# A graph-attention layer on one core: eight short conditional parts in place of two copies of the aggregation

## The chip, the core and the metric

The kernel runs on one core of a Trainium2 chip. The metric is the device time of one execution in microseconds, as the median of several runs. Engines are named as in the profile: PE is TensorE (PEld its weight loads, PEq and PEldq what its sequencer does itself, such as register work and branches), DVE is VectorE, ACT is ScalarE, POOL is GpSimd, SP is SyncE, from whose queue the transfers are issued.

## What is computed

For each of 32 batches, with x of 512 x 1024 and adj of 512 x 512 whole numbers:

```
Wh  = x @ W                                   # 512 x 1024, 16 heads of 64
e   = leaky_relu(Wh . a1 + Wh . a2)           # one value per row and head
att = softmax(where(adj == 0, -9e15, e)) * adj
h'  = att @ Wh                                # per head
out = layernorm(x + elu(h'))
```

In a row, att has one value for all neighbours, so h' is adj @ Wh with each row and head scaled afterwards. The setup draws adj as 0 or 1.

## The kernel before

Work goes batch by batch; a batch has T = 4 tiles of 128 rows, the inner dimension of the first product has K = 8 blocks of 128, and the 1024 columns are two halves of 512. Batch 0 and batch 31 stand in the program by themselves, batches 1 to 30 in a loop over 15 turns with two batches each (`over_batches`, L169 to L175; `Fori` at L172). Every engine has its own such program, and the engines order themselves by semaphores.

**Products.** To keep precision, each 32-bit operand is split into a high part that TensorE multiplies and a low part, the rest. ACT makes the high parts, DVE the low ones. A product x @ W takes three multiplications per block: high by high, low by high, high by low (`product`, L279 to L281). A batch has 4 x 2 x 8 x 3 = 192 of them. Each Wh half is then evicted and split again (L441 on ACT, L520 on DVE), and a copy times a_sum goes into the attention scores (L524).

**Aggregation.** `aggregate` (L303 to L320) computes adj @ Wh in eight halves g, in the order of `HP_ORDER` (L163): row tile t and column half h, each in one of four banks `hp_ps`. A half adds up over four tiles j. With adj's high part alone a j has two multiplications (by Wh_high, L316, and Wh_low, L318), with its low part as well four. Whether the low part is needed depends on the data: DVE counts rows with values too large for the high part alone, the counts are moved into one row by a transfer (L252), reduced by DVE to `wide_count` (L639), and TensorE's sequencer reads that number into a register (L343). It then branches (L345): `aggregate` stands there twice in the program, once with both parts (128 multiplications), once behind Else with the high part alone (64).

**What orders TensorE.** The next half into a bank waits until DVE has scaled the half that was there (`z_ready`, L307; DVE's L580). Halves of row tile 0 wait for each Wh_low half (L313). The last product waits for `wide_count_ready` (L339), and the branch carries the wait for `adjT_low_ready` (L344). All that stands in order in one instruction stream: its sequencer prepares each wait, passes multiplications and weight loads on to the engine, and executes register work and branches itself. The instructions come to the core by an instruction queue of the DMA (q8 in the profile).

Of the kernel before, what the change touches and what calls it, by code (L numbers as in the profile page):

```python
# [5 lines left out]
P = 128  # L6
# [16 lines left out]
def gat_layer(nc, x, xT, adj, adjT, W, a, out):  # L23
# [3 lines left out]
    T, K, D, N, H, F = 4, 8, 1024, 512, 16, 64  # L27
# [3 lines left out]
    with ExitStack() as ctx:  # L31
        def sb(name, shape, dt=F32):
            return ctx.enter_context(nc.sbuf_tensor(name, shape, dt))

        def psum(name, shape):
            return ctx.enter_context(nc.psum_tensor(name, shape, F32))
# [9 lines left out]
        Wh_high = sb("Wh_high", [P, T, D], F32R)  # L46
        Wh_low = sb("Wh_low", [P, T, D], F32R)
        adjT_raw = sb("adjT_raw", [P, T, N], I32)
        adjT_high = sb("adjT_high", [P, T, N], F32R)
        adjT_low = sb("adjT_low", [P, T, N], F32R)  # L50
# [39 lines left out]
        hp_ps = [psum(f"hp_ps{g}", [P, BANK]) for g in range(4)]  # L90
# [6 lines left out]
        def split_place(n):  # L97
            if n == 2:
                return [w[:, T - 1, :].rearrange("p (k i) -> p k i", k=K) for w in (Wh_high, Wh_low)]
            return [w[:, n % 2, :, :] for w in (xT_high, xT_low)]  # L100

        def Wh_bank(n, h):

            return hp_ps[h] if n == 2 else Wh_ps[n % 2][h]
# [64 lines left out]
        def over_batches(batch):  # L169

            batch(0, True, False)
            with ctx_engine[0].Fori(0, B // 2 - 1) as turn:  # L172
                batch(2 * turn + 1, False, False)
                batch(2 * turn + 2, False, False)
            batch(B - 1, False, True)  # L175
# [94 lines left out]
        @block.tensor  # L270
        def _(pe):
            ctx_engine[0] = pe

            def product(n, t, k, h):

                high, low = (w[:, k, :] for w in split_place(n if n in (0, 1, 2) else 4 + t))
                cols = slice(h * BANK, (h + 1) * BANK)
                to = Wh_bank(n if n == 2 else 4 + t, h)[:]
                nc.tensor.matmul(to, high, W_high[:, k, cols], start=(k == 0), stop=False)  # L279
                nc.tensor.matmul(to, low, W_high[:, k, cols], start=False, stop=False)  # L280
                return nc.tensor.matmul(to, high, W_low[:, k, cols], start=False, stop=(k == K - 1))  # L281

            def first_products():

                for k in range(K):
                    for t in range(2):
                        piece = 2 * (k // PIECE) + t + 1
                        high, low = xT_high[:, t, k, :], xT_low[:, t, k, :]
                        halves = [(Wh_ps[t][h][:], slice(h * BANK, (h + 1) * BANK)) for h in range(HALVES)]
                        pe.wait_ge(piece_high, piece)  # L290
                        for h, (to, cols) in enumerate(halves):
                            pe.wait_ge(W_high_ready, h + 1 if k == 0 else k + 2)
                            nc.tensor.matmul(to, high, W_high[:, k, cols], start=(k == 0), stop=False)  # L293
                        pe.wait_ge(piece_low, piece)
                        for h, (to, cols) in enumerate(halves):
                            nc.tensor.matmul(to, low, W_high[:, k, cols], start=False, stop=False)  # L296
                        for h, (to, cols) in enumerate(halves):
                            pe.wait_ge(W_low_ready, h + 1 if k == 0 else k + 2)
                            done = nc.tensor.matmul(to, high, W_low[:, k, cols], start=False, stop=(k == K - 1))  # L299
                            if k == K - 1:  # L300
                                done.then_inc(Wh_done, 1)

            def aggregate(b, first, adj_parts):  # L303
                for g, (t, h) in enumerate(HP_ORDER):
                    cols = slice(h * BANK, (h + 1) * BANK)
                    if not first or g >= 4:
                        pe.wait_ge(z_ready, 8 * b + g - 3)  # L307
                    elif g < 2:

                        pe.wait_ge(Wh_a_ready, 2 * 2 + g + 1)  # L310
                    for j in range(T):
                        if t == 0:
                            pe.wait_ge(Wh_low_ready, 2 * (T * b + j) + h + 1)  # L313
                        for part in adj_parts:
                            weights = part[:, j, t * P:(t + 1) * P]
                            nc.tensor.matmul(hp_ps[g % 4][:], weights, Wh_high[:, j, cols],  # L316
                                             start=(j == 0 and part is adjT_high), stop=False)
                            done = nc.tensor.matmul(hp_ps[g % 4][:], weights, Wh_low[:, j, cols], start=False,  # L318
                                                    stop=(j == T - 1 and part is adj_parts[-1]))
                    done.then_inc(hp_done, 1)  # L320


            pe.wait_ge(warm_ready, 1)
            for i in range(9):
                nc.tensor.matmul(hp_ps[3][:], warm[:, 0:P], warm[:], start=True, stop=True)

            def batch(b, first, last):
                if first:
                    first_products()
                for t in range(2 if first else 0, T):  # L330
                    n = T * b + t
                    pe.wait_ge(xT_low_ready, n - 1)
                    for h in range(HALVES):
                        if not (first and t == 2):

                            pe.wait_ge(Wh_a_ready, 2 * (n - 2) + h + 1)
                        for k in range(K):
                            if t == T - 1 and h == 1 and k == K - 1:
                                pe.wait_ge(wide_count_ready, b + 1)  # L339
                            done = product(t if first else None, t, k, h)  # L340
                        done.then_inc(Wh_done, 1)

                wide = pe.value_load(wide_count[0:1, 0:1], min_val=0, max_val=N)  # L343
                pe.wait_ge(adjT_low_ready, T * b + T)  # L344
                with pe.If(wide > 0):  # L345
                    aggregate(b, first, (adjT_high, adjT_low))
                with pe.Else():
                    aggregate(b, first, (adjT_high,))

            over_batches(batch)  # L350

        @block.scalar
# [428 lines left out]
```

## Time and profile before

| | |
|---|---|
| median of 3 runs | 1885.88 us (1884.92 to 1887.4) |
| the profiled execution | 1887.61 us, its span 1885.8 us |
| mean granted TensorE clock | 0.995 |
| TensorE busy | 1866.1 us, 99% of the span, 8201 multiplications |
| VectorE, ScalarE, GpSimd busy | 76%, 53%, 16% |

The span runs from the first to the last instruction in the profile; the device time holds some 2 us around it. Multiplications are pipelined, so the next starts before the one before has ended: what one costs is read from start to start.

### The profile page before, as it was taken

How to read it: one execution, taken by the hardware profiler on the slowest of the kernel's cores; microseconds unless marked ns; L12 is line 12 of the kernel's file. 1: busy time of each engine (PE TensorE's matmuls, PEld its weight loads, DVE VectorE, ACT ScalarE, POOL GpSimd, SP SyncE). 2: the span in 40 equal slices, each digit the busy share in tenths (PEclk: the TensorE clock that was granted, in tenths of full speed). 3: DMA queues.
4: the chain of work that ended last, by engine and by line, in shares of the span. 5: the costliest groups of instructions: out<-in, count | busy, mean ns of one | idle time of the engine just before them, and what ended most of it. 6: DMA issues, size and time to landing. Idle time of an engine off the chain costs nothing.

```text
span 1885.8 us, 28643 instructions
## 1 busy us (share of the span) xinstructions
PE 1866.1 (99%) x8201; PEld 1542.3 (82%) x8201; DVE 1426.2 (76%) x2748; ACT 1000.5 (53%) x1487; POOL 300.6 (16%) x1033
## 2 busy tenths in 40 slices
PE   9999999999999999999999999999999999999996
PEld 7878888888888888888888888888888888888885
DVE  7767777787777777777777778777777777777777
ACT  5545555445554455554555544555445555455554
POOL 0111111111111111111111111111111111111111
PEclk9999999999999999999999999999999999999998
DMA  8334543444444444444454444444444544444422
GB/s 307 123 119 145 167 150 133 133 131 164 156 133 133 147 144 169 138 133 137 145 167 150 133 133 131 164 156 133 132 148 144 169 138 135 136 145 167 150 95 79
DMA packets 99237, 274.01 MB, mean 145 GB/s; under 512 B 15120, under 2 KB 16144, under 8 KB 99088
## 3 DMA queue, kind: packets, MB, share of 16 engines
q1 hardware_dynamic: 99216, 273.74, 44.0%
q8 instruction: 12, 0.20, 0.0%
q14 instruction: 9, 0.07, 0.0%
HBM read 206.57 MB, written 67.11 MB: 145 GB/s over the span
## 4 chain that ended last, share of the span: by engine, by line
PE 98%; ACT 0%; POOL 0%; DVE 0%; DMA 0%; issue 0%; DVEq 0%; SPq 0%
PE Wh_ps L281 24%; PE Wh_ps L279 24%; PE Wh_ps L280 24%; PE hp_ps L316 12%; PE hp_ps L318 12%; PE Wh_ps L293 0%; PE Wh_ps L296 0%; PE Wh_ps L299 0%; DMA z<-in_W 0%; PE hp_ps L281 0%; PE hp_ps L280 0%; PE hp_ps L279 0%; POOL rstd L732 0%; ACT e_buf L370 0%; DVE z L580 0%
## 5 line engine op out<-in xcount | busy, mean ns | idle before, releaser
L279 PE MATMUL Wh_ps<-W_high,xT_high 128*128 128x512 f32 x2000 | 778.0, 389 | 0.0
L280 PE MATMUL Wh_ps<-W_high,xT_low 128*128 128x512 f32 x2000 | 778.0, 389 | 0.0
L281 PE MATMUL Wh_ps<-W_low,xT_high 128*128 128x512 f32 x2000 | 778.0, 389 | 0.0
L520 DVE TENSOR_TENSOR Wh_low<-Wh_ps,Wh_high 128x512 fp32r<-128x512 f32 x254 | 174.4, 687 | 350.1 <-ACT Wh_high L441 350.1
L281 PEld LDWEIGHTS Wh_ps<-W_low,xT_high 128*128 128x128 f32 x2000 | 375.5, 188 | 77.9
L280 PEld LDWEIGHTS Wh_ps<-W_high,xT_low 128*128 128x128 f32 x2000 | 375.5, 188 | 77.8
L279 PEld LDWEIGHTS Wh_ps<-W_high,xT_high 128*128 128x128 f32 x2000 | 375.5, 188 | 77.8
L441 ACT ACTIVATE Wh_high<-Wh_ps 128x512 fp32r<-128x512 f32 x254 | 151.2, 596 | 485.7 <-PE Wh_ps L281 484.2
L316 PE MATMUL hp_ps<-Wh_high,adjT_high 128*128 128x512 f32 x1024 | 400.2, 391 | 3.0 <-issue 3.0
L318 PE MATMUL hp_ps<-Wh_low,adjT_high 128*128 128x512 f32 x1024 | 400.0, 391 | 0.0
L316 PEld LDWEIGHTS hp_ps<-Wh_high,adjT_high 128*128 128x128 f32 x1024 | 193.4, 189 | 43.6 <-issue 3.4
L318 PEld LDWEIGHTS hp_ps<-Wh_low,adjT_high 128*128 128x128 f32 x1024 | 193.3, 189 | 40.2
L580 DVE TENSOR_TENSOR z<-hp_ps,att_scale 128x512 f32<-128x512 f32 x256 | 176.4, 689 | 35.2 <-PE hp_ps L318 31.4
L730 POOL TENSOR_TENSOR rstd<-var,eps 128x1 f32<-128x1 f32 x128 | 24.2, 189 | 964.3 <-ACT e_buf L370 964.3
L524 DVE TENSOR_TENSOR Wh_a<-Wh_ps,a_sum 128x512 f32<-128x512 f32 x254 | 172.4, 679 | 0.0
L505 DVE SCALAR_TENSOR_TENSOR e_buf<-e_buf,x_row 128x1024 f32<-128x1024 f32 x126 | 153.7, 1220 | 12.9 <-ACT e_buf L366 12.9
L370 ACT ACTIVATE e_buf<-z,bias 128x1024 f32<-128x1024 f32 x126 | 143.5, 1139 | 36.6 <-DVE bias L513 36.6
L529 DVE TENSOR_REDUCE head_sum<-Wh_a 128x16 f32<-128x1024 f32 x128 | 155.8, 1217 | 3.3
L510 DVE SCALAR_TENSOR_TENSOR z<-z,e_buf 128x1024 f32<-128x1024 f32 x126 | 154.0, 1222 | 3.2
L375 ACT ACTIVATE z<-z,shift,rstd 128x1024 f32<-128x1024 f32 x125 | 153.9, 1231 | 0.8 <-POOL shift L737 0.8
L381 ACT ACTIVATE prob<-expo 128x96 f32<-128x96 f32 x64 | 16.5, 258 | 259.3 <-DVE expo L552 259.3
L486 DVE TENSOR_TENSOR xT_low<-xT_raw,xT_high 128x1024 fp32r<-128x1024 f32 x125 | 152.0, 1216 | 0.0
(90 smaller groups left out, 1402.7 us busy)
## 6 DMA issues: line engine op xcount, KB each, us to landing
x_row<-in_x SPq DMA_DIRECT2D x128, 512.0 KB, 3.3
out<-z SPq DMA_DIRECT2D x127, 512.0 KB, 2.9
xT_raw<-in_xT SPq DMA_DIRECT2D x126, 512.0 KB, 4.4
adj_row<-in_adj SPq DMA_DIRECT2D x128, 256.0 KB, 2.6
adjT_raw<-in_adjT SPq DMA_DIRECT2D x128, 256.0 KB, 2.8
x_row<-in_W SPq DMA_DIRECT2D x4, 512.0 KB, 7.7
z<-in_W SPq DMA_DIRECT2D x3, 512.0 KB, 6.5
xT_raw<-in_xT SPq DMA_DIRECT2D x8, 128.0 KB, 6.4
```

Of the source, the lines that this page charges most:

```text
L279: nc.tensor.matmul(to, high, W_high[:, k, cols], start=(k == 0), stop=False)
L280: nc.tensor.matmul(to, low, W_high[:, k, cols], start=False, stop=False)
L281: return nc.tensor.matmul(to, high, W_low[:, k, cols], start=False, stop=(k == K - 1))
L316: nc.tensor.matmul(hp_ps[g % 4][:], weights, Wh_high[:, j, cols], start=(j == 0 and part is adjT_high), stop=False)
L318: done = nc.tensor.matmul(hp_ps[g % 4][:], weights, Wh_low[:, j, cols], start=False, stop=(j == T - 1 and part is adj_parts[-1]))
L375: nc.scalar.activation(z[:, t, :], z[:, t, :], ACT.Identity, bias=shift[:, t:t + 1], scale=rstd[:, t:t + 1]).then_inc(norm_ready, 1)
L505: nc.vector.scalar_tensor_tensor(place[t], place[t], -1.0, x_row[:, t, :], ALU.add, ALU.add).then_inc(residual_ready, 1)
L510: nc.vector.scalar_tensor_tensor(z[:, t, :], z[:, t, :], 0.0, place[t], ALU.max, ALU.add, accum_out=row_sum[:, t:t + 1]).then_inc(y_ready, 1)
L520: nc.vector.tensor_tensor(Wh_low[:, t, cols], bank, Wh_high[:, t, cols].bitcast(F32), ALU.subtract).then_inc(Wh_low_ready, 1)
L524: nc.vector.tensor_tensor(Wh_a[:, cols], bank, a_sum[:, cols], ALU.mult).then_inc(Wh_a_ready, 1)
L529: nc.vector.tensor_reduce(head_sum[:, t, :], Wh_a[:].rearrange("p (h f) -> p h f", f=F), AX.X, ALU.add).then_inc(head_sum_ready, 1)
L580: nc.vector.tensor_tensor(z[:, t, h * BANK:(h + 1) * BANK].rearrange("p (a f) -> p a f", f=F), hp_ps[g % 4][:].rearrange("p (a f) -> p a f ...
```

## The change

`aggregate` stands in the program once and takes the register `wide`. It always runs the 64 multiplications with adj's high part. In each of the eight halves, ahead of the last of them, there is a conditional part with the half's eight multiplications by adj's low part, which the sequencer jumps over where `wide` is 0. The branch and Else around `aggregate` are gone; the wait for `adjT_low_ready` stands ahead of it.

```diff
-            def aggregate(b, first, adj_parts):
+            def aggregate(b, first, wide):
                 for g, (t, h) in enumerate(HP_ORDER):
                     cols = slice(h * BANK, (h + 1) * BANK)
+                    rows = slice(t * P, (t + 1) * P)
+                    to = hp_ps[g % 4][:]
                     if not first or g >= 4:
                         pe.wait_ge(z_ready, 8 * b + g - 3)
...
                     for j in range(T):
                         if t == 0:
                             pe.wait_ge(Wh_low_ready, 2 * (T * b + j) + h + 1)
-                        for part in adj_parts:
-                            weights = part[:, j, t * P:(t + 1) * P]
-                            nc.tensor.matmul(hp_ps[g % 4][:], weights, Wh_high[:, j, cols],
-                                             start=(j == 0 and part is adjT_high), stop=False)
-                            done = nc.tensor.matmul(hp_ps[g % 4][:], weights, Wh_low[:, j, cols], start=False,
-                                                    stop=(j == T - 1 and part is adj_parts[-1]))
+                        nc.tensor.matmul(to, adjT_high[:, j, rows], Wh_high[:, j, cols], start=(j == 0), stop=False)
+                        if j == T - 1:
+                            with pe.If(wide > 0):
+                                for i in range(T):
+                                    for part in (Wh_high, Wh_low):
+                                        nc.tensor.matmul(to, adjT_low[:, i, rows], part[:, i, cols],
+                                                         start=False, stop=False)
+                        done = nc.tensor.matmul(to, adjT_high[:, j, rows], Wh_low[:, j, cols],
+                                                start=False, stop=(j == T - 1))
                     done.then_inc(hp_done, 1)
...
                 wide = pe.value_load(wide_count[0:1, 0:1], min_val=0, max_val=N)
                 pe.wait_ge(adjT_low_ready, T * b + T)
-                with pe.If(wide > 0):
-                    aggregate(b, first, (adjT_high, adjT_low))
-                with pe.Else():
-                    aggregate(b, first, (adjT_high,))
+                aggregate(b, first, wide)
```

## Rows read from the trace of the kernel before

**Rows 1.** The page: busy us and instructions; the chain's shares; a group of L316.

```profile
PE 1866.1 (99%) x8201; PEld 1542.3 (82%) x8201; DVE 1426.2 (76%) x2748; ACT 1000.5 (53%) x1487; POOL 300.6 (16%) x1033
...
PE 98%; ACT 0%; POOL 0%; DVE 0%; DMA 0%; issue 0%; DVEq 0%; SPq 0%
...
L316 PE MATMUL hp_ps<-Wh_high,adjT_high 128*128 128x512 f32 x1024 | 400.2, 391 | 3.0 <-issue 3.0
```

**Rows 2.** Busy time by stretch (us:us, length, engines, granted clock, DMA share, GB/s).

```profile
core 0: us, PE busy (x) PEld busy (x) DVE busy (x) ACT busy (x) POOL busy (x), PEclk, DMA share, GB/s
20.00:109.30 89.30, 89.30 (x395) 73.94 (x395) 69.17 (x133) 42.76 (x69) 13.45 (x48) 1.00 0.57 196
109.30:112.10 2.80, 0.46 (x3) 0.04 (x1) 1.29 (x2) 1.54 (x2) 0.00 (x0) 1.00 0.59 192
112.20:118.90 6.70, 6.11 (x15) 4.79 (x15) 1.82 (x2) 0.00 (x0) 0.00 (x0) 0.50 0.02 5
...
173.80:289.85 116.05, 116.05 (x513) 96.13 (x512) 88.25 (x170) 62.07 (x92) 18.66 (x64) 1.00 0.44 145
```

**Rows 3.** Waits of PE: line and releaser, us in total, times, longest.

```profile
PE hp_ps L316 <- issue: 3.0, 1, 3.0
```

**Rows 4.** Timeline of PE around 110 us and its last multiplication: start, duration, what.

```profile
109.37 0.39 PE L281 MATMUL Wh_ps<-W_low,xT_high 128*128 128x512 f32 x1
112.79 0.77 PE L316 MATMUL hp_ps<-Wh_high,adjT_high 128*128 128x512 f32 x1 [3.03 <-issue]
...
119.40 0.39 PE L316 MATMUL hp_ps<-Wh_high,adjT_high 128*128 128x512 f32 x1
...
1870.86 0.39 PE L318 MATMUL hp_ps<-Wh_low,adjT_high 128*128 128x512 f32 x1
```

**Rows 5.** Branch L345: ns min/median/max, first and last start; whole run, 100-120, 200-1800 us.

```profile
L345 PEldq COMPARE_BRANCH  x32: 216/216/4278, 49.9 to 1853.6; - x32
...
L345 PEldq COMPARE_BRANCH  x1: 4278/4278/4278, 108.2 to 108.2; - x1
...
L345 PEldq COMPARE_BRANCH  x28: 216/216/224, 230.3 to 1796.8; - x28
```

**Rows 6.** DMA queues (packets, MB, share of 16 engines): whole run; 136-140; 166-167 us.

```profile
q8 instruction: 12, 0.20, 0.0%
...
q8 instruction: 1, 0.02, 1.5%
...
q8 instruction: 1, 0.02, 6.0%
```

**Rows 7.** The instruction queue in 80 to 81 and in 109 to 111.5 us.

```profile
q8 instruction: 1, 0.02, 6.2%
...
q8 instruction: 1, 0.02, 4.3%
```

**Rows 8.** DMA queues: in 54 to 55 us, and in 184 to 1809 us.

```profile
q8 instruction: 1, 0.02, 5.8%
...
q1 hardware_dynamic: 84672, 234.93, 44.1%
```

**Rows 9.** Sequencer work: L339 in 104-106, L343 in 100-112, DVE's L639, L313 in 112-114 us.

```profile
L339 PEldq ALU_OP  x1: 32/32/32, 104.9 to 104.9; - x1
...
L343 PEldq TENSOR_LOAD <-wide_count x1: 310/310/310, 107.5 to 107.5; - x1
...
107.17 0.27 DVE L639 TENSOR_REDUCE wide_count<-wide_flat 1x1 int32<-1x128 f32 x1
...
L313 PEldq EVENT_SEMAPHORE  x2: 51/51/51, 112.7 to 113.3; - x2
```

**Rows 10.** Timeline of DVE and PE in a later batch of the loop.

```profile
345.42 0.67 DVE L520 TENSOR_TENSOR Wh_low<-Wh_ps,Wh_high 128x512 fp32r<-128x512 f32 x1
...
347.88 0.39 PE L316 MATMUL hp_ps<-Wh_high,adjT_high 128*128 128x512 f32 x1
...
348.71 0.69 DVE L520 TENSOR_TENSOR Wh_low<-Wh_ps,Wh_high 128x512 fp32r<-128x512 f32 x1 [2.02 <-ACT Wh_high L441]
```

## The prediction

> **What bounds the kernel now.** I first read the page's busy shares and its chain of work that ended last. TensorE is busy 99% of the span, and the chain is TensorE for 98% [rows 1]. The reader should see that a microsecond leaves this kernel only where TensorE stands still or runs at the lower clock. So I looked next for both. A full turn of the loop (two batches) has none: 116.05 us of 116.05 us busy at a granted clock of 1.00 [rows 2]. It holds 512 multiplications, so one costs 116.05 / 512 = 0.2267 us from start to start. (The 389 ns that the page gives as one's duration overlaps the next and is not used.)
>
> The table of waits then names, behind the start-up, one single place where TensorE sat idle: 3.0 us ahead of L316, with "issue" as its releaser [rows 3]. "Issue" means that no semaphore held it: the instructions were not there. The timeline puts this at 109.37 to 112.79 us, where the aggregation of batch 1, the first batch inside the loop, begins. What follows is slow as well: from 112.2 to 118.9 us 15 multiplications take 6.70 us, 0.45 each, and the granted clock is 0.50, which is 1.2 GHz of 2.4 [rows 2]; before it fell, the engine had done nothing since the end of the work that began at 109.37.
>
> Why were there no instructions? TensorE's sequencer has one branch per batch at L345, which jumps over the whole wide copy of the aggregation to the narrow copy behind Else. adj holds only 0 and 1, so its low parts are zero and all 32 batches take that jump: L316 has 1024 executions, 32 x 32 [rows 1], and the wide copy would have twice as many. The branch takes 216 ns as a median, but 4278 ns once, at 108.2 us [rows 5]. Meanwhile, between 109 and 111.5 us, a packet of the instruction queue is under way (4.3% of 16 engines over 2.5 us, 1.7 us of one engine) [rows 7]. So the jump of batch 1 went to code that was not on the core, and the sequencer waited for it.
>
> **Why that jump and not the others.** The instruction queue brought 12 packets, 0.20 MB, about 16 KB each [rows 6]. Where the code runs straight they come some 28 us apart (one between 136 and 140, one between 166 and 167 us) [rows 6]; 28 / 0.2267 is 123 multiplications, or with their weight loads about 246 instructions, and some register work. So a packet holds about 250 instructions, and the next one comes while the one before it is executed, as the absence of idle time shows. The wide copy is 8 x 4 x 2 x 2 = 128 multiplications, 256 instructions and some waits, so its jump skips slightly more than one packet: from most places of a packet it lands in the next one, but from a packet's last few instructions in the second next, which nobody has asked for. The transfer before the jump of batch 1 came between 80 and 81 us [rows 7], when the sequencer entered the packet ahead of the transferred one; by 108.2 us it had gone on for 28 us and stood near that packet's end. That is an inference from these times, but it explains why one jump in 32 stalls. After the first turn no instruction packet comes from 184 to 1809 us (the table has a row of q1 alone) [rows 8], so the loop body stays on the core, and all 28 jumps there take 216 to 224 ns [rows 5].
>
> **The change, part by part.**
>
> 1. The long jump goes. What it cost, from the starts in [rows 4]: from 109.37 to 119.40 us there are 17 steps in 10.03 us; at the normal pace they take 17 x 0.2267 = 3.85. The excess is **6.18 us**. Of this the gap itself is 112.79 - 109.37 - 0.23 = 3.19, and the low clock behind it 2.99. Nothing takes it up later, since TensorE is never idle again before its last multiplication and its work sets the end.
>
> 2. Eight branches per batch come, 256 in all, each jumping over 8 multiplications, 16 instructions, about a fifteenth of a packet. Its target is in the same packet or in the next. I cost a fetch for them at nothing; the cover is the sequential loading that already hides every other packet. In an aggregated stretch the sequencer passes one packet's worth in some seven halves, 7 x 8 x 0.2267 = 12.7 us, against 4.3 us for the one fetch that was not asked for ahead.
>
> 3. The 256 branches themselves. The bounds of one are 0 and its full 216 ns [rows 5] on TensorE's path: 0 to 55.3 us. Below nothing is excluded, for outside the stall there is no idle time to win. I take 0, by the nearest row: the turn in [rows 2] contains two such branches and has no idle time. What hides it is the sequencer's lead. At L339 it computes, at 104.9 us [rows 9], the wait for the third last multiplication of the products, which starts at 109.37 - 2 x 0.2267 = 108.92 [rows 4]: 4.0 us or 17 multiplications ahead. The lead shrinks at one place, the value load at L343, which in batch 1 starts at 107.5, once the reduction at L639 has delivered the count (107.17 + 0.27) [rows 9]. Now the branch follows in 0.75 us with 1.3 us of work left; after the change it comes seven multiplications (1.6 us of work) later, so the cover grows. Per half the sequencer then needs: two halves were issued in 0.6 us after the stall, from the first to the second event wait of L313 (112.7 to 113.3) [rows 9], so 0.3 us, plus 0.22 for the branch and at most some 0.2 for new thresholds; against 8 x 0.2267 = 1.81 us of TensorE's work. Without this cover it would be the 55.3 us above.
>
> 4. Waits ahead of the new branches. In halves 0 and 2 a branch stands only one multiplication behind the wait for Wh_low of the last tile. Behind that wait are queued the branch, the last multiplication and the following halves, and DVE waits for these. In the batch from 347.88 us on, that tile's halves are ready at 345.42 + 0.67 = 346.09 and 348.71 + 0.69 = 349.40; TensorE wants them at 347.88 + 6 x 0.2267 = 349.24 and 347.88 + 22 x 0.2267 = 352.87 [rows 10]. That is 3.2 and 3.5 us early, some fifteen branches' worth. The bank waits (z_ready) stand seven multiplications ahead of a branch, whose 1.6 us cover it whenever they end. The wait for adjT_low moves from the branch to an instruction of its own or the first weight load, 51 ns as the waits of L313 [rows 9], hidden by the same lead.
>
> 5. Multiplications, their number, banks and weight loads stay. No DMA issue and no other engine is touched. The tail, from the last multiplication's start at 1870.86 to 1885.8, stays [rows 4].
>
> The Trainium skill, "Runtime: NRT & Kernel Launch", section "Instruction fetch mechanics", has a rule for this: TensorE's store holds 2048 instructions, loaded ahead in sequence in blocks of 256, and a taken branch whose target is not loaded waits for a fetch. The packet size, the 4278 ns [rows 5 to 7] and the turns without packets [rows 8] agree: by it the loop body, now at least 2 x 2 x (192 + 128 + 64) = 1536 instructions and then 2 x 2 x (192 + 128) = 1280, fits both times, and the sum is the same. What it says against the change is weighed at rival B.
>
> **The sum.** -6.18 + 0 + 0. The profiled execution took 1887.61 us around a span of 1885.8, and would take 1881.4. It lies 1.73 us over the median of the runs, 1885.88; I take the same amount off that: **1879.7 us**, a ratio of 0.9967.
>
> **The rivals.**
>
> A. The gap is in every run, but the low clock behind it is not. In the trace the clock fell between 112.1 and 112.2 us [rows 2], only 0.6 us before TensorE resumed; work that had resumed before the fall would have begun at 1.00. The runs before spread over 2.5 us, which fits. Then the median loses 3.19 alone: 1882.7. Against it: nothing else shows what moved those runs.
>
> B. Taken branches stop the loading ahead, and packet borders inside aggregated stretches now stall on first passage. This is the case on the slower side. First passages are batches 0, 1, 2 and 31; such a stretch is about 286 instructions long with what is skipped, some 1.1 packets, so 4 or 5 borders at up to 6.18 each: -6.18 + 4.5 x 6.18 = +21.6, 1907. It decides from the second stalled border on; one gives back the gain exactly. Against it: after batch 0's taken branch at 49.9 us [rows 5] a packet came at 54 to 55 us all the same [rows 8], inside the aggregation, and TensorE was busy for all of 89.30 us there [rows 2]. (The Trainium skill's section named above says that branching breaks sequential prefetch, and that kernels prefer unrolling where they can; the packet at 54 us speaks against that here.)
>
> C. The branch empties the sequencer's lead each time: 256 x 0.216 = 55.3, 1935. Against it stand the 31 other branches of L345 without idle time [rows 3, 5].
>
> D. The stall only moves, since some page of code is met cold anyhow: 1885.9.
>
> **How the numbers follow.** My forecast 0.66, A 0.16, D 0.09, B 0.06, C 0.03. 0.2% is 3.8 us, about what a measurement of this kernel can tell from no change: the line is 1882.1. Faster: the forecast's 0.66 and a quarter of A, 0.70. Slower: B and C, 0.09. Within: the rest, 0.21. The range takes the forecast with the runs' spread (1878.0) and A with its spread (to 1884.2); this leaves out D, B and C, 0.18.
>
> **What would show it.** In the profile after: no TensorE idle ahead of the aggregation, no stretch at clock 0.50 near 110 us, branches of some 216 ns at their new line, 256 of them, none of microseconds; a whole turn still 116.05 us; 11 or 12 instruction packets. Wrong would be: a branch of over 1 us with an idle TensorE, a turn longer than 116.05 us, or a last multiplication not some 6 us earlier than 1870.86.

## The result and the profile after

The changed kernel takes 1880.45 us (median of 9 runs, 1880.08 to 1883.32) against 1886.31 before (9 runs, 1884.92 to 1887.4): 5.86 us less, a ratio of 0.9969 (95% interval 0.9961 to 0.9978, so the gain is small but clear of the scatter). Forecast were 1879.7 and 0.9967. The profiled execution took 1880.95 us with a span of 1879.1, where before it was 1887.61 and 1885.8.

The page of the changed kernel, busy times and the shares of the chain that ended last, against [rows 1]:

```profile
PE 1861.4 (99%) x8201; PEld 1539.0 (82%) x8201; DVE 1426.7 (76%) x2748; ACT 1002.9 (53%) x1487; POOL 300.7 (16%) x1033
...
q8 instruction: 10, 0.16, 0.0%
...
PE 98%; ACT 0%; POOL 0%; DMA 0%; DVE 0%; issue 0%; SPq 0%; DVEq 0%
```

The counts of every engine are the same, and so is what bounds the kernel. The instruction queue brought 10 packets where it brought 12 [rows 6]. Nothing in these lines shows where the 6 us went; the timeline of TensorE around 110 us does (start, duration, what):

```profile
108.82 0.39 PE L281 MATMUL Wh_ps<-W_low,xT_high 128*128 128x512 f32 x1
109.04 0.39 PE L317 MATMUL hp_ps<-Wh_high,adjT_high 128*128 128x512 f32 x1
...
112.67 0.39 PE L317 MATMUL hp_ps<-Wh_high,adjT_high 128*128 128x512 f32 x1
...
1864.12 0.39 PE L324 MATMUL hp_ps<-Wh_low,adjT_high 128*128 128x512 f32 x1
```

The first line is batch 1's last product, and the next multiplication follows 0.22 us later. In [rows 4] it followed after 3.42. The same 17 steps as there, to the third line, now take 112.67 - 108.82 = 3.85 us instead of 10.03: **6.18 us** less. The rest of the difference in the last multiplication's start, 1870.86 - 1864.12 = 6.74, is the 0.55 by which the product line stood earlier already (108.82 against 109.37). It comes from a start-up that differs between executions: batch 0's last product, ahead of the first aggregation, was 0.55 earlier as well (50.79 against 51.34).

The stretches around the same work as in [rows 2] (us:us, length, busy times and counts of PE, PEld, DVE, ACT, POOL, granted clock, DMA share, GB/s), and all executions of the new branch (ns min/median/max, first and last start):

```profile
103.00:120.00 17.00, 17.00 (x77) 14.08 (x76) 13.11 (x36) 7.82 (x10) 0.00 (x0) 1.00 0.24 80
120.00:168.10 48.10, 48.10 (x214) 39.85 (x213) 35.21 (x66) 26.01 (x41) 9.33 (x32) 1.00 0.52 173
168.10:284.15 116.05, 116.05 (x514) 96.12 (x513) 88.27 (x171) 62.21 (x93) 18.64 (x64) 1.00 0.44 145
```

```profile
L319 PEldq COMPARE_BRANCH  x256: 202/208/365, 49.6 to 1860.1; - x128
...
L319 PEldq COMPARE_BRANCH  x200: 202/208/216, 284.7 to 1733.1; - x100
```

The granted clock is 1.00 where it was 0.50, 116.05 us of the loop hold as many multiplications as in [rows 2] (514 against 513) although a turn now has 16 branches where it had two, and none of the 256 branches waited microseconds for code (365 ns at most, against 4278 in [rows 5]). The second branch line is the window from 284 to 1735 us.

### The profile page after: what moved, and what is told of

Same layout as the page of the kernel before. It is cut to its first block, busy times and chain, and to the rows that moved or that the text cites. A ratio compares the mean times of both kernels' runs of the same rounds, so it can differ in the third digit from the quotient of the medians.

```text
span 1879.1 us, 28867 instructions
## 1 busy us (share of the span) xinstructions
PE 1861.4 (99%) x8201; PEld 1539.0 (82%) x8201; DVE 1426.7 (76%) x2748; ACT 1002.9 (53%) x1487; POOL 300.7 (16%) x1033
## 4 chain that ended last, share of the span: by engine, by line
PE 98%; ACT 0%; POOL 0%; DMA 0%; DVE 0%; issue 0%; SPq 0%; DVEq 0%
PE Wh_ps L281 24%; PE Wh_ps L279 24%; PE Wh_ps L280 24%; PE hp_ps L324 12%; PE hp_ps L317 12%; PE Wh_ps L299 0%; PE Wh_ps L293 0%; PE Wh_ps L296 0%; DMA z<-in_W 0%; PE hp_ps L281 0%; PE hp_ps L280 0%; PE hp_ps L279 0%; POOL rstd L735 0%; ACT e_buf L373 0%; DVE z L583 0%
## 5 line engine op out<-in xcount | busy, mean ns | idle before, releaser
L279 PE MATMUL Wh_ps<-W_high,xT_high 128*128 128x512 f32 x2000 | 778.0, 389 | 0.0
L279 PEld LDWEIGHTS Wh_ps<-W_high,xT_high 128*128 128x128 f32 x2000 | 375.5, 188 | 77.8
```

## The experiments

**Theory.** What the change removed is one wait for code: the jump of batch 1 started in the last instructions of its packet, and a jump of slightly over one packet then lands beyond the next one. The new branches cost nothing, since the sequencer is ahead of TensorE. **Rivals:** a long jump is dear on first passage wherever it stands; the branches do cost something, and the gain is a difference of two terms; the changed kernel merely stands at a lucky place.

Counted in the built program (a multiplication as two instructions), the jump of batch 0 goes over 259 instructions, those of batches 1 and 2 over 271, and these two stand 812 apart. All idle instructions below are waits for a semaphore that has long had its value. Each ratio below is to the kernel before on the same chip, whose median was 1886.29 us for some experiments and 1886.63 for the others.

### 1 and 2. The kernel before, moved by some instructions

```diff
                         for k in range(K):
...
+                            if first:
+                                i = 16 * (t - 2) + 8 * h + k
+                                for _ in range(100 * (i + 1) // 32 - 100 * i // 32 + 1):
+                                    pe.wait_ge(warm_ready, 1)
                             done = product(t if first else None, t, k, h)
```

This puts 65 idle instructions among batch 0's last products, counted in the built program, which packs the 132 waits into fewer instructions; with 402 in place of 100 it is 211. Nothing else changes: both copies and the long jumps stand.

> The kernel before, with 65 idle instructions (waits that are long fulfilled) ahead of batch 0's last products, so that all later code lies 65 instructions further on. Theory (what cost 6.2 us is where the jump of batch 1 starts in its packet of 256 instructions): the target is then in the next packet, L345 takes under 0.5 us in batch 1, no idle time and no lower clock near 110 us, time 6 us below before: about 1880.3, as the changed kernel, with both copies still there. Rival (a jump over a whole copy is dear on first passage, wherever it stands): the stall stays, 1886.3.

Measured: 1881.02 us, ratio to the kernel before 0.9973 (0.9963 to 0.9984).

> The kernel before, with 211 idle instructions in the same place. Counted in the program the jumps of batches 1 and 2 are 271 instructions long and stand 812 apart, so this shift takes batch 1's jump off its packet's end and puts batch 2's there. Theory: the stall of some 3 us and the lower clock leave 110 us and show at batch 2, some 172 us; total as before, 1886 (plus up to 1 for the waits if the sequencer does not hide them). Rival (only the first passage of the loop matters, or the jump's length): the stall stays near 110 us, 1886, or vanishes, 1880.

Measured: 1886.28 us, ratio 1.0 (0.999 to 1.0009). The branch (L349 in both kernels) with 65 idle instructions, in the stretches 40 to 60 and 100 to 120 us:

```profile
L349 PEldq COMPARE_BRANCH  x1: 1787/1787/1787, 49.0 to 49.0; - x1
...
L349 PEldq COMPARE_BRANCH  x1: 334/334/334, 107.8 to 107.8; - x1
```

The same branch with 211, at 100 to 120 and 160 to 180 us; then TensorE's timeline at the second; then the busy times of the stretch behind it (columns as above):

```profile
L349 PEldq COMPARE_BRANCH  x1: 338/338/338, 107.4 to 107.4; - x1
...
L349 PEldq COMPARE_BRANCH  x1: 4361/4361/4361, 165.7 to 165.7; - x1
```

```profile
167.23 0.39 PE L281 MATMUL Wh_ps<-W_low,xT_high 128*128 128x512 f32 x1
170.37 0.47 PE L316 MATMUL hp_ps<-Wh_high,adjT_high 128*128 128x512 f32 x1 [2.75 <-issue]
```

```profile
170.30:177.00 6.70, 6.63 (x29) 5.53 (x30) 4.23 (x12) 0.38 (x2) 0.00 (x0) 1.00 0.01 2
```

With 65, batch 1's jump is served at once, and the kernel with both copies and all long jumps gains 5.3 us. It does not gain quite the 5.9: batch 0's jump, moved too, now waits 1.8 us, and the first multiplication behind it starts 0.49 us after the last one ahead of it (50.47 to 50.96) instead of 0.23. That is a near miss of the same mechanism. By the same count that jump now starts soon after its packet was entered, and an instruction packet is still under way when it starts at 49.0 (the queue from 48.4 to 49.5 us):

```profile
q8 instruction: 1, 0.02, 5.4%
```

With 211, batch 1's jump is served and batch 2's waits 4.4 us, as counted beforehand. So the place in the packet decides. That a long jump is dear wherever it stands is refuted.

With 211 again, the line from 170.30 to 177.00 us shows a granted clock of 1.00 (the third number from its end): in this execution the clock did not fall behind a gap of 3.14 us between starts. Its device time is 1884.28, while six of the kernel's eleven runs lie at 1886 to 1886.4. The mean granted clock of each run tells the two cases apart: the three at 0.997 took 1883.08 to 1884.61 us, the eight at 0.996 took 1885.59 to 1887.39.

### 3. The changed kernel with the same 65 idle instructions

The same lines as above, in the changed kernel.

> The changed kernel with the same 65 idle instructions as in shift65 (all later code lies 65 further on). Theory: with jumps of 16 instructions it doesn't matter where the code stands, and the sequencer hides the waits: 1880.4, within 0.6 us, no idle time, no branch over 0.5 us. Rival (the changed kernel is fast by a lucky place): 1881 to 1886 with a stall of microseconds at some branch.

Measured: 1880.39 us, ratio to the kernel before 0.9969 (0.9958 to 0.998). No branch in it takes over 0.4 us. The same move that helped the kernel before by 5.3 us does nothing here, and the idle instructions cost nothing.

### 4 to 6. None, four and eight branches in each half

None (the conditional part is left out):

```diff
                         nc.tensor.matmul(to, adjT_high[:, j, rows], Wh_high[:, j, cols], start=(j == 0), stop=False)
-                        if j == T - 1:
-                            with pe.If(wide > 0):
-                                for i in range(T):
-                                    for part in (Wh_high, Wh_low):
-                                        nc.tensor.matmul(to, adjT_low[:, i, rows], part[:, i, cols],
-                                                         start=False, stop=False)
```

Four (in place of those lines, in every j; eight has the `with` inside the `for`, and so one multiplication in each part):

```diff
+                        with pe.If(wide > 0):
+                            for part in (Wh_high, Wh_low):
+                                nc.tensor.matmul(to, adjT_low[:, j, rows], part[:, j, cols],
+                                                 start=False, stop=False)
```

> The changed kernel without the conditional parts: the multiplications by adj's low parts are left out, and the 256 branches with them (the value load stays). Theory (256 branches cost TensorE nothing): the time of the changed kernel, 1880.4, within 0.5 us. Rival (each branch is exposed a little, say 10 ns): 2.6 us less, 1877.9.

> The changed kernel with four conditional parts in each half in place of one: 1024 branches in all. Theory (a branch costs the sequencer 0.22 us and some gap, and is hidden as long as a half needs less of the sequencer than TensorE's 1.81 us): 4 x 0.28 + 0.3 + thresholds = 1.5 to 1.7 us per half, hidden: 1880.5, at most 1883. Rival (a branch is exposed in part or whole): 768 branches more at up to 0.216 = up to 166 us more, 2046.

> The changed kernel with eight conditional parts in each half, one behind the other around single multiplications: 2048 branches. Theory: the sequencer needs 8 x 0.28 + 0.3 + 0.1 = 2.6 us per half against 1.81 of TensorE's work, so 0.8 us of each half is exposed, less what the lead of 4 us carries over (two to three halves per batch): 256 x 0.8 = 205, less some 70: 1990 to 2100. Rival (branches cost nothing on TensorE's path however many): 1880.

| branches in a half | us | ratio to the kernel before |
|---|---|---|
| none | 1880.42 | 0.9968 (0.9956 to 0.998) |
| one (the change) | 1880.45 | 0.9969 (0.9961 to 0.9978) |
| four | 1880.43 | 0.9969 (0.9958 to 0.998) |
| eight | 1990.57 | 1.0552 (1.0536 to 1.0569) |

So 256 branches cost nothing and 1024 cost nothing; 2048 cost 110 us. That is what a cover looks like that is used up. With eight, the timeline of an aggregation shows the sequencer's own pace:

```profile
306.12 0.50 PE L322 MATMUL hp_ps<-Wh_low,adjT_high 128*128 128x512 f32 x1
306.45 0.40 PE L317 MATMUL hp_ps<-Wh_high,adjT_high 128*128 128x512 f32 x1
306.69 0.47 PE L322 MATMUL hp_ps<-Wh_low,adjT_high 128*128 128x512 f32 x1
...
308.44 0.50 PE L322 MATMUL hp_ps<-Wh_low,adjT_high 128*128 128x512 f32 x1
```

From 306.12 to 308.44 there are eight starts: 2.32 us where the engine alone takes 1.81, or 0.29 us for one branch with one multiplication. Over the run it is (1990.57 - 1880.45) / 256 = 0.43 us per half, a little less than 2.32 - 1.81 = 0.51, because each aggregation begins with some lead: in this one the first sixteen multiplications, 297.13 to 300.54 us, still start at the full pace. My 0.8 was too high: it counted 2.6 us for a half, by adding issue time and thresholds that the 0.29 seems to hold already. The 70 us taken off for the lead were too much as well (256 x 0.51 = 131, of which 110 were paid), so that the time lies at the lower end of what was expected is in part two errors that offset each other. Four branches with their multiplications need 4 x 0.29 = 1.16, which leaves 0.65 for the half's other four, and they disappear.

### 7. A longer jump in batch 0

```diff
                         for part in adj_parts:
...
+                        if len(adj_parts) > 1 and first:
+                            for _ in range(4):
+                                nc.tensor.matmul(hp_ps[g % 4][:], adjT_low[:, j, t * P:(t + 1) * P], Wh_high[:, j, cols],
+                                                 start=False, stop=False)
```

In the kernel before; the lines stand ahead of the loop over `part`, and only in the copy that is never run.

> The kernel before with 128 more multiplications in batch 0's wide copy, which is never executed: 256 instructions, so all other code keeps its place in the packets, and only batch 0's jump grows from 259 to 515 instructions. Theory (a jump stalls whose target lies beyond the next packet): a second stall near 52 us beside that near 110 us, each 3.2 us and up to 3.0 for the lower clock: 1886.3 + 3.2 to 6.2 = 1889.5 to 1892.5. Rival (the stall has to do with the loop's first turn alone): 1886.3.

Measured: 1888.89 us, ratio 1.0016 (1.0007 to 1.0025). The branch in 40 to 60 and in 100 to 120 us; TensorE at the first of the two, and its waits for issue in the whole run (us in total, times, longest):

```profile
L349 PEldq COMPARE_BRANCH  x1: 3619/3619/3619, 48.9 to 48.9; - x1
...
L349 PEldq COMPARE_BRANCH  x1: 5064/5064/5064, 109.8 to 109.8; - x1
```

```profile
50.33 0.39 PE L281 MATMUL Wh_ps<-W_low,xT_high 128*128 128x512 f32 x1
52.65 0.47 PE L320 MATMUL hp_ps<-Wh_high,adjT_high 128*128 128x512 f32 x1 [1.93 <-DVE Wh_low L524]
...
PE hp_ps L320 <- issue: 4.0, 2, 3.8
```

The second stall is there, as forecast, and the rival is out. It costs less than expected: 2.3 us in the medians (1888.89 - 1886.63, the kernel before on that chip), a gap of 2.32 - 0.23 = 2.1 at this place and 0.4 soon after, without a lower clock. The releaser in the line at 52.65 misleads: it names DVE's L524, but the branch ran until 48.9 + 3.6 = 52.5 us, and TensorE started at 52.65. Nor is the price of one jump fixed. Batch 1's, which the edit doesn't touch, took 5.1 us here against 4.3 in [rows 5], and TensorE stood still for 3.8 us behind it against 3.0. The instruction queue has no packet from the jump's start until 112.5 us, where in [rows 7] one is under way between 109 and 111.5; here it comes in 112.5 to 113.6 us (the second line), and until then the data transfers' queue keeps the 16 engines busy for nearly all of the time (the first line, 109.8 to 112.5 us). At batch 0's cheaper jump it has little to do until the packet begins (the last line, 48.9 to 49.85 us):

```profile
q1 hardware_dynamic: 250, 0.94, 99.2%
...
q8 instruction: 1, 0.02, 5.5%
...
q1 hardware_dynamic: 4, 0.01, 3.2%
```

That these transfers hold the packet up is likely, but no run varied them.

### 8. Long conditional parts: a loop that doesn't stay on the core

```diff
-                                    for part in (Wh_high, Wh_low):
+                                    for part in (Wh_high, Wh_low) * 5:
```

In the changed kernel; the parts are never run, so only the jumps (80 instructions) and the loop's body (2380 instead of 1356) grow.

> The changed kernel with five times as many multiplications in each conditional part, never executed: jumps of 80 instructions, and a loop body of 2380 instructions in place of 1356. Theory (eight packets of 256 stay on the core, the rest is loaded ahead in sequence): instruction packets in every turn, some 9 or 10, hidden in the straight run; exposed is at most the jump back to the loop's start, 4.3 us less the sequencer's lead of 4.0, up to 0.5 us in each of 15 turns: 1880 to 1888. Rival 1 (the loop's size doesn't matter): no packets after the first turn, 1880.4. Rival 2 (loading ahead doesn't keep up with jumps in a body that isn't held): a stall of 3 us or more in most aggregations, 1880 + 30 x 3 = 1970 or more.

Measured: 1953.22 us, ratio 1.0353 (1.0328 to 1.0379). Instruction packets from 300 to 420 us; the loop's own branch and the new branch; all waits of TensorE for issue (us in total, times, longest):

```profile
q8 instruction: 10, 0.16, 0.5%
```

```profile
L172 PEldq COMPARE_BRANCH  x15: 76/5892/6604, 177.5 to 1874.9; - x15
...
L319 PEldq COMPARE_BRANCH  x256: 208/223/1010, 49.1 to 1932.3; - x128
```

```profile
PE Wh_ps L279 <- issue: 49.7, 27, 3.1
```

The first half of the theory held: the code is fetched anew in every turn, some 10 packets, and the 256 short jumps through it never stall TensorE; all its waits for issue are at L279, in the products behind the jump back. The second half missed. I expected at most 0.5 us for each jump back. It takes 5.9 us instead of 4.3, leaves two gaps per jump and sometimes the lower clock (0.50 from 305.2 to 311.8 us): (1953.22 - 1880.45) / 14 = **5.2 us** per turn. Behind the jump's own wait there is a second gap, and another instruction packet is under way ahead of it (the last line, the queue from 304.1 to 305.3 us):

```profile
301.10 0.39 PE L324 MATMUL hp_ps<-Wh_low,adjT_high 128*128 128x512 f32 x1
303.85 0.49 PE L279 MATMUL Wh_ps<-W_high,xT_high 128*128 128x512 f32 x1 [2.36 <-issue]
...
306.49 0.59 PE L279 MATMUL Wh_ps<-W_high,xT_high 128*128 128x512 f32 x1 [0.76 <-issue]
...
q8 instruction: 1, 0.02, 4.6%
```

## Why the prediction was right, and where it was not

**The size.** Step 1 forecast 6.18 us, and the profiles show 6.18 on the same 17 multiplications. The medians differ by 5.86, 0.32 less than the sum. I put this down to the low clock's part, 2.99, which isn't the same in every execution; for the kernel before itself that isn't shown. The other 0.43 us by which 1879.7 was too low is the starting point: the median before was 1885.88 in three runs and 1886.31 in nine. The varying clock is what rival A was about. Single runs escape, three of eleven in experiment 2 by their clocks, but the median run pays nearly the whole sum (5.86 of 6.18).

**The cause.** "Why that jump and not the others" inferred the end of a packet from the times of two packets. Experiments 1 and 2 show it: 65 instructions take that stall away without the change, 211 move it to batch 2. (The borders of the packets stand in no view; both moves came out as counted from them.) So the change does not save by having less code as such, and not by the copy that fell away; it saves because no jump is longer than a fraction of a packet. A lucky place of the kernel before would have left almost nothing to gain: the kernel moved by 65 is 0.6 us above the changed one.

**Step 3, the branches at 0.** Shown by the row of none, one and four. The bound above, 55.3 us, was far off because the cover holds four branches per half, though not eight. The median is 208 ns, not 216. The 0.3 + 0.22 + 0.2 us of the sequencer for a half were not measured by themselves; eight branches and eight multiplications together took 2.32.

**Step 2 and rival B.** Refuted for short jumps: in the changed kernel no branch of the first passages takes over 365 ns, and in experiment 8 loading ahead keeps up in all 30 aggregations of a loop that has to be fetched each time. The Trainium skill, "Runtime: NRT & Kernel Launch", section "Instruction fetch mechanics", says that branching breaks sequential prefetch: a taken branch whose target isn't in the current window of two pages has to wait for a fetch. The runs agree with that. By the count, the target lies beyond the next packet where a branch took 4278, 4361 and 3619 ns, and 5892 is a loop's jump back to code that was dropped; where the target lies in the current or the next packet, branches took some 0.2 to 0.4 us, up to 1.0 in experiment 8 and 1.8 in the near miss of experiment 1. Its 2048 instructions for TensorE's store agree with the bodies that stayed (1626 before, 1356 after) and the one that did not (2380). Rival B let every taken branch stop the loading ahead, wherever its target lies, and that the runs don't show.

**Rival C** fell with the four branches, **D** with the turns and the 256 branches of the changed kernel; experiment 1 shows a small form of D, the 1.8 us at batch 0, in the kernel before moved by 65.

**What missed.** Forecast were 11 or 12 instruction packets; there were 10. The step took one packet off by eye. Counted, the program shrinks from 3222 to 2705 instructions, and 517 is two packets of some 250. And nothing in the prediction said outright that a plain move of the code would bring nearly as much; the sum could not show it, for it only took the stall away.

## What to carry to other kernels

Where an engine that is always busy stands still once for "issue" just behind a branch, look at the branch's longest execution and at the instruction queue: a jump over more than a packet of some 250 instructions waits for code or not by where it happens to stand, so keep skipped parts short, or expect that unrelated edits move the time by 6 us. Short skipped parts are free as long as the sequencer's work between them (0.29 us for a branch with one multiplication) stays under the engine's; at eight per 1.81 us they cost 110 us. Keep a loop's body, skipped code included, within what stays on the core (1626 instructions did, 2380 did not), or each turn pays some 5 us.

## What the runs showed of the hardware that I had not expected

- With eight branches the page's busy time hides the loss. A stretch of 200 us shows TensorE busy for 199.69 us, and TensorE's waits for issue come to 2.4 us in the whole run, while the kernel runs 110 us longer. A multiplication's modelled duration (0.39 us and more) covers gaps of 0.1 us between starts. What shows it is the count in the window, 838 against 884 with four branches, and with it the busy time of the weight loads, 151.60 against 165.71 (the waits, then the stretch from 200 to 400 us with eight, then with four):

```profile
PE Wh_ps L279 <- issue: 2.2, 14, 0.2
...
PE hp_ps L322 <- issue: 0.2, 1, 0.2
```

```profile
200.00:400.00 200.00, 199.69 (x838) 151.60 (x837) 142.19 (x270) 105.07 (x155) 29.48 (x108) 1.00 0.43 138
```

```profile
200.00:400.00 200.00, 200.00 (x884) 165.71 (x883) 151.17 (x293) 106.22 (x159) 32.46 (x112) 1.00 0.46 151
```

- A loop's jump back to dropped code is dearer than a forward one: 5.9 us of branch against 3.6 to 5.1, and a second gap behind it.
- A near miss has a price too: batch 0's jump in the kernel moved by 65 waited 1.8 us while a packet was still under way, of which TensorE saw some 0.3 (0.49 - 0.23 between starts).
